# Graph network: ring places given back by true last steps, and each attribute load issued between two stores

**Profile.** The page is one execution under the profiler, slowest core; times in us unless marked ns, Lnnn a source line. Parts: engine busy times, 40 slices in busy tenths (PEclk is TensorE's granted clock), DMA queues, the critical chain, the costliest instruction groups (busy, mean ns, idle before and its releaser), DMA issues. The chain is left out here.

```text
span 1524.3 us, 30684 instructions
## 1 busy us (share of the span) xinstructions
PE 1251.6 (82%) x7578; PEld 978.0 (64%) x7579; DVE 946.8 (62%) x2304; ACT 504.8 (33%) x1114; POOL 1041.1 (68%) x1087
## 2 busy tenths in 40 slices
PE   3693479998888787768899989985799999999995
PEld 2493367776666565746777777754566666766674
DVE  8798466765555575376444444567566666666666
ACT  2592234333333203023333333303333333333332
POOL 5477774777777735776577777760577777777755
PEclk9786699999999998679999999997799999999998
DMA  7535587887777623469788888842476677767742
GB/s 225 177 94 144 131 244 204 254 243 221 230 221 221 199 59 71 103 173 275 215 243 240 244 244 242 247 133 91 122 202 207 208 207 207 205 202 207 207 137 68
DMA packets 242861, 288.29 MB, mean 189 GB/s; under 512 B 77322, under 2 KB 216183, under 8 KB 242047
## 3 DMA queue, kind: packets, MB, share of 16 engines
q1 hardware_dynamic: 186873, 176.99, 37.8%
q0 software_dynamic: 43008, 105.58, 26.5%
q10 hardware_dynamic: 12906, 4.81, 1.5%
HBM read 212.98 MB, written 74.63 MB: 189 GB/s over the span
## 5 line engine op out<-in xcount | busy, mean ns | idle before, releaser
L1634 PE MATMUL bank<-ring,work 128*128 x1408 | 388.9, 403 | 64.3 <-issue 43.6
L1881 POOL DMA_INDIRECT ring<-node_dram,tile_src x314 | 298.7, 951 | 147.3 <-issue 89.0
L262 POOL DMA_INDIRECT ring<-atable_dram,tile_src x314 | 318.5, 1014 | 111.8 <-issue 91.4
L262 POOL DMA_INDIRECT ring<-btable_dram,tile_src x314 | 301.0, 958 | 109.3 <-issue 88.4
L1634 PEld LDWEIGHTS bank<-ring,work 128*128 128x128 f32 x1408 | 244.3, 192 | 139.7 <-issue 114.8
L1651 DVE TENSOR_TENSOR nodes<-bank,nodes 128x260 f32 (+1 forms) x352 | 149.4, 424 | 182.5 <-PE bank L1634 179.7
L1953 PE MATMUL bank<-ring,work 128*128 x704 | 197.0, 404 | 9.2 <-ACT ring L1899 3.8
L1992 DVE TENSOR_TENSOR work<-bank,ring 128x512 f32<-128x512 f32 x157 | 108.6, 692 | 121.6 <-PE bank L1939 121.6
L1953 PEld LDWEIGHTS bank<-ring,work 128*128 128x128 f32 x704 | 120.4, 190 | 85.6 <-issue 75.9
L1672 DVE TENSOR_TENSOR ring<-ring,step_ex (+1 forms) x157 | 113.0, 720 | 90.5 <-POOLq L256 90.5
L1939 PE MATMUL bank<-w_comb,work 128*128 128x256 f32 x628 | 163.5, 382 | 0.0
(11 more groups left out here) (259 smaller groups left out, 1813.9 us busy)
## 6 DMA issues: line engine op xcount, KB each, us to landing
ring<-parts_dram SPq DMA_DIRECT2D x157, 384.0 KB
parts_dram<-work SPq DMA_DIRECT2D x80, 384.0 KB
parts_dram<-hot SPq DMA_DIRECT2D x76, 384.0 KB, 3.4
x_nodes<-in_edge_attr_dram SPq DMA_DIRECT2D x40, 256.0 KB
hot<-in_edge_attr_dram SPq DMA_DIRECT2D x38, 256.0 KB
x_nodes<-in_edge_attr_dram SPq DMA_DIRECT2D x40, 128.0 KB
ring<-atable_dram,tile_src POOLq DMA_INDIRECT x314, 3.5
ring<-btable_dram,tile_src POOLq DMA_INDIRECT x314, 4.0
```

What stands on the lines that cost most here:

```text
L262: pool.indirect_dma_start(self.ring[:, t % (2 * RING), :], None, table_dram, bass.IndirectOffsetOnAxis(ap=k.tile_src[:, t:t + 1], axis=0)) ...
L1634: last = pe.matmul(ps[b], onehot[:, s % MSGS, n, :], pair[:, n * cols:(n + 1) * cols], start=n == 0, stop=n == 1)
L1881: pool.indirect_dma_start(node[:, q % HELD, n, :], None, table_dram, bass.IndirectOffsetOnAxis(ap=k.tile_src[:, t:t + 1], axis=0)).then_in ...
```

**Timings so far.**

| | us |
|---|---|
| median of three runs | 1526.34 |
| profiled execution, its span | 1526.28, 1524.3 |
| busy: PE, DVE, POOL, ACT | 1251.6, 946.8, 1041.1, 504.8 |
| steps of stage a on PE, first and last gather of the stage | 204.4 to about 573, 91.7 and 549.1 |
| steps of stage b on PE, first and last gather of the stage | 688.6 to 1040, 612.3 and 1024.9 |
| DVE multiply of stage a (L1672), idle before it, all for landed gathers | 90.5 |
| PE matmul of the sum (L1634), idle before it for landed gathers (stage b) | 4.0, in 7 waits |
| POOL gathers of a and b (L262), idle before them for PE's steps | 40.5, in 36 waits |
| PE attribute transpose (L1474), idle before it for attribute loads | 9.4 in 3 waits in a, 4.5 in one in b |

**Reference program.**

```python
def gat_conv(x, src, dst, W, a_s, a_d, b, heads, ch):
    h = (x @ W).reshape(-1, heads, ch)
    al_s = jnp.einsum('nhc,hc->nh', h, a_s)
    al_d = jnp.einsum('nhc,hc->nh', h, a_d)
    e = jax.nn.leaky_relu(al_s[src] + al_d[dst], 0.2)
    m = jax.ops.segment_max(e, dst, num_segments=N)
    ex = jnp.exp(e - m[dst])
    denom = jax.ops.segment_sum(ex, dst, num_segments=N)
    alpha = ex / denom[dst]
    out = jax.ops.segment_sum(alpha[:, :, None] * h[src], dst, num_segments=N)
    return out.reshape(-1, heads * ch) + b
# first layer, self loops added to src and dst:
h = relu(layernorm(x)); h1 = relu(gat_conv(h, ..., 4, 64)); x = x + gat_conv(h1, ..., 1, 256)
# second layer, edge_h is (40000, 128), dist is (40000, 64):
h = relu(layernorm(x))
m1 = (h @ W_node + b_node)[src] * (dist @ W_dist + b_dist)
m2 = edge_h @ W_edge + b_edge
m = tanh(concatenate([m1, m2], 1) @ W_comb)
s = segment_sum(m, dst); x = x + s / norm(s, axis=1)
```

**Patch.** The table `release` holds, for the first 32 pairs, the step after which the pair is no longer used: the node tile of its last edge plus the pair's number plus one. It is computed on VectorE at the start and copied to one partition by a DMA. GpSimd reads a word of it before it uses the ring place of one of these pairs again, and waits for that step; later pairs keep the old rule. Landings are counted by pair and no longer by tile, on 16 semaphores for 32, and reported once in two tiles. In the queue of attribute loads and product stores, the load of a later group stands between the two stores of a group and no longer behind them.

```diff
-LANDING = 32
-BEHIND = 24
+LANDING = 16
+BEHIND = 12
+EXACT = 32
...
+    k.release = k.sb("release", [1, EXACT], I32)
...
-    def report(self, pool, t):
-        pool.wait_ge(self.landing[t % LANDING], 16 * (t // LANDING + 1))
-        pool.sem_inc(self.landed, 1)
+    def report(self, pool, q):
+        pool.wait_ge(self.landing[q % LANDING], 32 * (q // LANDING + 1))
+        pool.sem_inc(self.landed, 2)
     def gather(self, k, pool, table_dram, t):
-        if t >= BEHIND:
-            self.report(pool, t - BEHIND)
+        if t % 2 == 0 and t // 2 >= BEHIND:
+            self.report(pool, t // 2 - BEHIND)
         pool.indirect_dma_start(self.ring[:, t % (2 * RING), :], None, table_dram,
                                 bass.IndirectOffsetOnAxis(ap=k.tile_src[:, t:t + 1], axis=0)
-                                ).then_inc(self.landing[t % LANDING], 16)
+                                ).then_inc(self.landing[t // 2 % LANDING], 16)
...
+        sp.wait_ge(after_ready, 1)
+        sp.dma_start(k.release[:, :].rearrange("a (p n) -> a p n", n=2), after_i[0:EXACT // 2, :]
+                     ).then_inc(k.release_in, 16)
         sp.wait_ge(rows_out, 16 * 4)
...
         link(dve.tensor_tensor(key_f, key_i, pair_i, ALU.add))
+        dve.tensor_scalar(after_i, key_f, 1.0, None, ALU.add).then_inc(after_ready, 1)
...
         def body(it):
             for g in range(2):
                 n = 2 * it + g
-                for h in range(2):
-                    store(2 * n + h, h)
+                store(2 * n, 0)
                 if not isinstance(n, int) or n + 2 < 2 * iters:
                     load(n + 2, g)
+                store(2 * n + 1, 1)
...
             if t >= 2 * RING and t % 2 == 0:
-                pool.wait_ge(summed, t // 2 - RING + NT)
+                p = t // 2 - RING
+                if p < EXACT:
+                    last_step = pool.value_load(k.release[0:1, p:p + 1], min_val=1, max_val=STEPS)
+                    pool.wait_ge(summed, last_step)
+                else:
+                    pool.wait_ge(summed, p + NT)
             rows.gather(k, pool, table_dram, t)
-        for t in range(TILES - BEHIND, TILES):
-            rows.report(pool, t)
+        for q in range(PAIRS - BEHIND, PAIRS):
+            rows.report(pool, q)
...
             if inputs:
                 pool.wait_ge(k.start_ready, 1)
+                pool.wait_ge(k.release_in, 16)
```

More of the change, by code:

```diff
@@ L293, in prepare_edges @@
     key_i = room.take(KEY_ROWS, [KEYS // 2], I32)
+    after_i = room.take(KEY_ROWS, [KEYS // 2], I32)
     key_f = room.take(KEY_ROWS, [KEYS // 2])
@@ L330, in prepare_edges @@
     dst_in = k.sem("dst_in")
+    after_ready = k.sem("after_ready")
+    k.release_in = k.sem("release_in")
     consts = k.sem("consts")
```

**Forecast.** GpSimd's gathers were taken to pace stage a, while TensorE was nearly fully busy in stage b. 1526.3 - 14.7 (stage a) - 2.5 (stage b) + 0.1 (extra start work) = 1509 us; 1502 to 1518, 8 times in 10.

**After the run.** The edit saved 0.5% of the run time.

The changed kernel took 1518.39 us (median of 8 runs, 1513.97 to 1522.99) beside 1525.7 us of the kernel before on the same chip: ratio 0.995, 95% interval 0.9935 to 0.9964. The medians differ by 7.3 us, and the ratio makes it about 7.6 us (0.005 of 1525.7), where 17 were forecast. The profiled execution took 1513.97 us, the shortest of the eight, with a span of 1512.0 us, so the pair of traces shows 12.3 us (1526.28 against 1513.97), more than the medians do.

A forecast was written before the change was run, and what follows sets the result against it.

The forecast's parts named there:

- the halt of 16.4 us: Stage a, after GpSimd's 80th gather: waiting for TensorE's step 20; exact release removes it, 16.1 us beyond the usual 0.30 gap.
- The term for slowed gathers: Stage a: some 30 us more of crowded DMA, where gathers run 4% slower, takes 1.2 us off the gain.
- 14.7 us for stage a: Message sum of stage a, paced by GpSimd's gathers: net time saved after all its smaller terms, 14.7 us.
- The load order: Attribute load goes out about one step earlier, ahead of a store; TensorE's attribute waits mostly unaffected, counted as 0.
- The halt of stage b: Same GpSimd halt in stage b, 13.71 us; with TensorE busy 18.41 of 20 us, only about 2.5 us return.
- The register reads: GpSimd in stage a: 32 reads of the release step, taking 1 us off the gain.
- the way to a slower kernel: Stage a: register reads stop GpSimd's instruction stream, 0.9 us a pair, 29 us against 16 won, about 1538; slower: 0.03.
- The earlier report of odd tiles: Stage a: odd tiles reported one gather earlier, adding 0.8 us to the gain.
- pair 32, where the old rule returns: GpSimd's ring: TensorE's 52 steps are done by then, by a few us only, so later pairs keep passing.

**Why the prediction was right in its direction and wrong in its size.**

**The main cause of the gain was named rightly.** The forecast said that stage a is paced by GpSimd's gathers, and that the halt of 16.4 us behind the 80th gather, while it waited for TensorE's step 20, reaches the end of the stage. With the load order as before and the rest of the change (exact release, landings counted by pair) the kernel took 1516.52 us beside 1523.87 (ratio 0.9952, interval 0.9939 to 0.9966), against 0.995 and 0.9939 for the whole change on two chips. In its trace the halt is gone and the last gather of stage a starts at 540.0 us for 549.1. So the gain of about 7.6 us comes from this halt, and needs no new load order, as far as the intervals tell.

**The term for slowed gathers was mis-sized, and its reason was wrong.** The forecast took 14.7 us for stage a: the 16.1 us of the halt, less 1.2 us for some 30 us more of crowded DMA at 4% slower gathers, less 1 for register reads, plus 0.8 for earlier reports. In the trace after the change gathers up to tile 159 lose 17.3 us above their usual 0.95 us, beside 11.4 before: 5.9 us in place of 1.2. That is what the last gather of the stage misses of the 16.1 us (it starts 10.2 us earlier). The 4% was too low already for the trace before: its gathers 84 to 144 come every 1.37 us, beside 1.26 from 400 to 420 us, which is 9%. The cause is VectorE. A gather on GpSimd that starts while VectorE is in its multiply, which has two inputs in SBUF, lasts until 0.82 us after the end of the multiply, in all 38 of the slow gathers from 216 to 560 us; only one that starts within about 0.02 us of the multiply's start escapes. With the stores of the stage cut to one row, which took the DMA engines from 0.89 to 0.51 busy, the gather still took 1079 ns; with VectorE's multiply replaced by a reduction of the same length and one SBUF input it fell from 1093 to 961 ns, and that kernel took 1496.56 us. The trace before would have told: stage b has the same DMA share as stage a, 0.83 beside 0.86, but 17 gathers counted in 20 us and not 15, and from 700 us on a gather takes 951 ns there, for 1079 from 240 to 320 us. I compared the wrong two windows, one early and one late in stage a, where both the DMA share and VectorE's work differ.

The Trainium skill, "SBUF — State Buffer", section "Who interferes with whom", says that a VectorE instruction with two SBUF inputs contends with a GpSimd instruction that reads SBUF, and, of VectorE's 2-port modes, that whoever issues first gets the shared pair for the whole instruction. The traces agree on the first: a gather takes 1.45 us behind a multiply; and in stage b, where VectorE's operations on the one-hot matrices have one tensor input in SBUF and its additions read one of their two inputs from PSUM, it takes 954 ns on the mean from 700 us on. On the second they agree only while VectorE is first: where the gather started 0.04 us ahead it took 0.95 us, but the multiply was not held up by it (0.69 us), so by this rule the gather did not hold the ports for its whole length.

**More of the ring means more time in that contention.** While TensorE is behind the gathers, VectorE's multiplies fall anywhere in a gather; once it has caught up, VectorE runs in step with them, and its multiply and every second gather start within 0.02 us of each other, which leaves the gathers at 0.95 to 0.97 us. Of the 38 slow gathers 28 lie before 330 us, and 10 near the end of the stage, from 498 us on. The change put gathers where GpSimd had stood still, in the stretch where they are slowed, and made that stretch longer: it runs from the first add to the first multiply that waits for a landed gather, 207.6 to 323.8 us before, with 16.4 us of halt in it, and 201.0 to 332.0 after. With the reduction of one SBUF input in place of the multiply the change was worth 13.2 us at the last gather, for 10.2 and 9.2 with the multiply, and 12.6 us in the whole (1509.12 us without the change, 1496.56 with it; one execution each, on two chips).

**The load order was not without effect, as the forecast had it (0).** TensorE waits 9.4 us for attribute loads before the change and 0.6 after it; these waits lie ahead of the sum, in the same loads and stores, and the first add of stage a comes 6.6 us earlier (2.9 in a second trace, 5.1 with the load order alone). Alone this part gave a ratio of 0.9984 (interval 0.9972 to 0.9995), through the halt, which shrank to 7.27 us. Once the exact release has taken the halt away, an earlier start brings stage a no earlier end that can be told (last gather at 538.9 and 539.9 us with both parts, 540.0 without the new load order), because the gathers and not the steps end it. So the two parts overlap, and they do not add up.

**The halt of stage b is worth nothing that can be seen.** The forecast took 2.5 us. From the last add of stage a to that of stage b it takes 467.1 us before, and 466.0 and 463.7 us in two traces of the changed kernel; but 467.0 with the old load order and the exact release, and 462.5 with the load order alone, where the halt of stage b is still 12.1 us. The values differ by 4.6 us without regard to the halt. No run changed the release in stage b alone. TensorE was busy 18.41 of 20 us in the stage (900 to 920 us, before), and its waits for landed gathers fell by 1.3 us only.

**The smaller terms.** The register reads cost nothing (1 us was taken off): the gaps between gathers stay at 0.30 us. So the way to a slower kernel that the forecast named, 0.9 us in the open for each of 32 reads, did not occur. The earlier report of odd tiles was given 0.8 us; from the last gather to the last add of stage a it takes 24.3 us before and 24.1 after, so 0.2 at most by this pair of traces; no run tried it alone. That pair 32, where the old rule returns, would just pass was right in stage a; in stage b GpSimd halts there for 1.69 us in one trace, not at all in the second, and for 4.85 us with the old load order, without a stage b that is longer in step with it.

**The sum with what was measured.** 14.7 us for stage a, less 4.7 for the slowed gathers, plus 1.0 for the register reads, less 0.8 for the reports, is 10.2 us, where the trace has the last gather. Without the 2.5 us of stage b the forecast would have been a gain of about 10 us and not 17. The measured 7.6 us is smaller still, and that rest is open.

**What stays open.** By the traces stage a ends 10.4 and 7.8 us earlier and the whole is 12.3 and 11.9 us shorter; by the ratios of the two sets of runs the gain is 7.6 and 9.3 us. The changed kernel's times spread over 9 and 12.6 us in its two sets, those of before over 4.3 and 6.9. Both traces of it are of executions at or below the median, and none shows what the long ones do. The kernel with the old load order and the exact release spread over 4.5 us (6 runs), that with the load order alone over 9 (12 runs), so the load order may have to do with it; that is only a comparison of ranges.

**What to carry to other kernels.**

When a stall is removed from the engine that paces a stage, ask in which surroundings its work will now run: here GpSimd stood still beside VectorE's two-input operations, now its gathers run beside them, and 5.9 of the 16.1 us go there. To tell what slows an instruction, line up each slow one with what the other engines do at its start, and look for a stretch that has one suspect without the other; here stage b had the DMA load without the slow gathers. An earlier start of an engine that does not end the stage is worth something only as long as another engine waits for it.

**What the runs showed of the hardware.**

An indirect gather of 128 rows on GpSimd takes 0.95 us. If VectorE is 0.04 us or more inside a multiply with two SBUF inputs at the gather's start, and over 0.13 us of it are left, the gather lasts until 0.82 us after the multiply's end. Where self-loop product, compare and multiply follow each other without a pause, at the start of the message sum of stage a, it lasts until 0.82 us after the last of them, and takes up to 2.00 us (the gather at 206.5 us of the trace after). A multiply that begins with the gather or later does not touch it, nor does one that began up to 0.018 us before it (72 gathers of the trace before). VectorE's multiply is not longer for a gather that waits for it (0.69 us); it is, by 0.02 to 0.05 us, where the two start within about 0.02 us of each other. A reduction with one SBUF input does nothing to a gather at any distance (86 gathers at 0.94 to 0.96 us). Taking the DMA engines from 0.89 to 0.51 busy changed the mean gather from 1093 to 1079 ns. A register read (0.29 us in the median) and a wait on its value, in front of each second gather, cost nothing that shows: the gaps stay at 0.30 us.
